# Small attention: the query's bias and scale on VectorE instead of ScalarE

### What does this kernel compute?

```python
h = _layernorm(x, ln1_g, ln1_b)
q = (h @ wq + bq).reshape(B, S, N_HEADS, dk)
k = (h @ wk + bk).reshape(B, S, N_HEADS, dk)
v = (h @ wv + bv).reshape(B, S, N_HEADS, dk)
scores = jnp.einsum('bqhd,bkhd->bhqk', q, k) / np.sqrt(dk)
attn = jax.nn.softmax(scores, axis=-1)
ctx = jnp.einsum('bhqk,bkhd->bqhd', attn, v).reshape(B, S, D)
x = x + ctx @ wo + bo
```

### What does the change do?

The query's bias and scale, an activation of ScalarE from PSUM to SBUF, becomes a `tensor_scalar` of VectorE right behind the masked key copy, ahead of the signal `d_km`. The scores wait for `d_km` where they waited for `d_qv`. ScalarE keeps the two value copies behind `d_km`, drops its wait for the scores of the step before, and the product with the values gets a wait for `d_qv` of its own.

```diff
@@ VectorE, attend @@
                     dve.scalar_tensor_tensor(km[:, (par + 1) % 2], A[1][:, P:2 * P].unsqueeze(1).broadcast_to([P, 4, P]), bk_col,
                                              const("head_in_half").unsqueeze(2).broadcast_to([P, 4, P]), ALU.add, ALU.mult)
+                    dve.tensor_scalar(qT[:, (par + 1) % 2], A[1][:, 0:P], -DK ** -0.5, bq_neg, ALU.mult, ALU.add)
                     dve.tensor_copy(direct[:, at(j + 1), :], A[1][:, 3 * P:3 * P + MOE_E].unsqueeze(1))
                     dve.drain().then_inc(d_km, 1)
@@ ScalarE, attend @@
                 if on(j + 1):
-                    wait(act, d_s, 2 * j)
                     wait(act, d_pv, j - 2)
                     wait(act, d_km, j + 2)
-                    act.activation(qT[:, (par + 1) % 2], A[1][:, 0:P], ACT.Identity, bias=bq_neg, scale=-DK ** -0.5)
                     for o in range(2):
@@ TensorE, attend @@
                 if on(j):
-                    wait(pe, d_qv, j + 1)
+                    wait(pe, d_km, j + 1)
                     for h in range(2):
...
                 if on(j - 2):
                     wait(pe, d_ctx, j - 2)
+                    wait(pe, d_qv, j - 1)
                     wait(pe, d_pts, 2 * j - 2)
```

### What did one profiled run look like?

One profiled execution on the slowest core, in us unless ns is written; L12 is line 12 of the kernel. 1 busy time (PEld: TensorE's weight loads), 2 busy tenths in 40 slices (PEclk: granted clock), 3 DMA queues, 4 the chain that ended last, 5 costly groups with the idle time before them and its releaser, 6 DMA issues.

```text
span 1824.1 us, 43570 instructions
## 1 busy us (share of the span) xinstructions
PE 1601.3 (88%) x10639; PEld 1341.8 (74%) x10640; DVE 1301.1 (71%) x3796; ACT 1150.1 (63%) x3804; POOL 953.4 (52%) x1774
## 2 busy tenths in 40 slices
PE   3999999999999968999999998789999991428887
PEld 2999999999999956776777776467777771318776
DVE  6788888888888865767777677568888875514544
ACT  0666666666666655777777774169999991025554
POOL 2455555555555522555555552047767763756555
PEclk8999999999999977999999999979999996559999
DMA  7900001000000100000000000000000003113330
GB/s 223 143 0 0 0 0 46 0 0 0 0 0 0 33 1 1 1 1 0 0 0 0 0 1 0 1 2 18 11 12 17 11 18 108 43 28 51 50 44 17
DMA packets 58342, 40.16 MB, mean 22 GB/s; under 512 B 10642, under 2 KB 54064, under 8 KB 58056
## 3 DMA queue, kind: packets, MB, share of 16 engines
q1 hardware_dynamic: 46008, 33.24, 8.3%
q0 software_dynamic: 12272, 6.22, 2.5%
HBM read 22.00 MB, written 20.11 MB: 23 GB/s over the span
## 4 chain that ended last, share of the span: by engine, by line
PE 63%; DVE 10%; issue 9%; DVEq 6%; ACT 5%; POOLq 3%; POOL 2%; SPq 1%; DMA 1%; ACTq 0%
PE bank L289 20%; PE bank L1815 7%; PE bank L1611 6%; PE bank L1635 6%; PE bank L1603 6%; PE bank L1835 3%; PE bank L1643 3%; ACT bank L1473 3%; DVE parts L1183 3%; PE bank L1827 2%; DVEq L1369 2%; DVEq L1374 2%; POOL sorted_x L723 1%; PE bank L1821 1%; POOLq L319 1%
## 5 line engine op out<-in xcount | busy, mean ns | idle before, releaser
L289 PE MATMUL bank<-parts 128*128 128x512 f32 x2304 | 599.3, 406 | 18.4 <-DVE parts L1183 4.5
L289 PEld LDWEIGHTS bank<-parts 128*128 128x128 f32 x2304 | 417.8, 190 | 145.0 <-DVE parts L1183 61.3
L636 POOL TENSOR_TENSOR parts<-arena,parts 128x512 fp32r<-128x512 f32 x128 | 164.6, 1286 | 196.9 <-ACT parts L1466 196.9
L1407 ACT ACTIVATE arena<-bank,small 128x128 f32<-128x128 f32 x512 | 179.9, 378 | 82.9 <-DVE small L1094 82.9
L1473 ACT ACTIVATE bank<-bank,vecT 128x512 f32<-128x512 f32 x256 | 169.5, 662 | 97.6 <-PE bank L289 96.3
L1516 ACT ACTIVATE arena<-bank,small 128x128 f32<-128x128 f32 x512 | 179.5, 385 | 2.2 <-DVE small L1313 2.2
L735 POOL DMA_INDIRECT out<-arena x71 | 109.7, 1546 | 82.2 <-DVE arena L1385 78.8
L1215 DVE TENSOR_TENSOR bank<-bank,arena 128x512 f32<-128x512 f32 x128 | 89.3, 698 | 81.3 <-ACT bank L1473 81.3
L1414 ACT ACTIVATE arena<-bank 128x512 f32<-128x512 f32 x128 | 76.5, 597 | 112.1 <-PE bank L289 107.2
L1570 ACT ACTIVATE arena<-bank,arena 128x128 f32<-128x128 f32 x284 | 81.0, 368 | 84.2 <-PE bank L1873 84.2
L1815 PE MATMUL bank<-arena 64*128 64x256 f32 x512 | 130.1, 410 | 1.1 <-ACT arena L1516 1.0
(11 more groups left out here) (371 smaller groups left out, 3602.9 us busy)
## 6 DMA issues: line engine op xcount, KB each, us to landing
sorted_x<-empty SPq DMA_DIRECT2D x1, 6772.5 KB, 62.4
arena<-sorted_x SPq DMA_DIRECT2D x71, 64.5 KB, 1.8
out<-big SPq DMA_DIRECT2D x16, 256.0 KB, 2.3
wide<-ids_rows SPq DMA_DIRECT2D x3, 896.0 KB, 11.0
big<-in_L_ffn_w SPq DMA_DIRECT2D x1, 2048.0 KB, 9.3
con<-in_constants SPq DMA_DIRECT2D x1, 1685.5 KB, 7.1
out<-arena POOLq DMA_INDIRECT x71
sorted_x<-wide,arena POOLq DMA_INDIRECT x64, 2.3
```

The source lines that it names most:

```text
L289: last = eng.matmul(dst, lhs[a], rhs[b], start=start and k == 0, stop=stop and k == 2)
L636: pool.tensor_tensor(hid_lo[:, c % 4], hid[:, (c // 2) % 2], hid_hi[:, c % 4].bitcast(F32), ALU.subtract).then_inc(lo_even, 1)
L1407: last = act.activation(prob[:, c, :], C[h][:, k * P:k * P + P], ACT.Exp, bias=negm[:, c:c + 1], scale=SCALE, accum_out=rsum[:, c:c + 1])
```

### What were the times without the change?

| what | before |
|---|---|
| median of 3 executions | 1825.9 us (1824.63 to 1826.64) |
| the profiled execution, its span | 1825.89 us, 1824.1 us |
| query copies of ScalarE (L1529), first and last start | 1192.8 us, 1500.5 us |
| 1220 to 1480 us: weight loads of the scores (L1815) idle until ScalarE's exponentials (L1516) end | 8.3 us, 49 times |
| the same stretch: VectorE's row minima (L1313) idle until the scores end | 0.6 us, 2 times |
| the same stretch: VectorE's key copy (L1318) idle with no releaser ("issue") | 3.4 us, 11 times, the longest 0.3 us |
| the same stretch: ScalarE's copy of the transposes (L1539) idle with no releaser | 12.8 us, 53 times; no other idle time on ScalarE |

### What was expected?

The prediction took VectorE, whose own work makes 4.86 of the 4.87 us step, to have almost no room for the new instruction: 64 x 0.15 = 10 us more, 1825.9 + 10 = 1836 us, range 1828 to 1843 us.

### What happened to the run time?

Run time stayed within half a per cent, up by 0.2%.

The changed kernel takes 1828.36 us (median of 16 executions, 1827.16 to 1829.85), the kernel before 1825.33 us beside it (16 executions, 1823.62 to 1827.29). The ratio is 1.002 with a 95% interval of 1.0013 to 1.0026: slower by 3.0 us, clear of noise, a third of the 10 us that were forecast. The profiled execution of after took 1829.8 us, its span is 1828.0 us against 1824.1 us.

The account below looks back on a forecast made before the run.

Parts of the forecast that it names:

- the growth of the looped step: Small-attention stage: VectorE's own work makes 4.86 of the 4.87 us step, so the step grows to about 5.02 us.
- the size of the new instruction: VectorE's query copy, reading 128 columns from PSUM, was estimated at 0.17 to 0.30 us.
- the step count: Small-attention stage: all 64 steps lose 0.15 us each, 10 us more in total.
- the rival's mechanism: ScalarE held the step, VectorE's gaps absorb the copy; step shrinks about 0.1 us until TensorE binds: 1819.5 us; faster: 0.17.
- the key signal comes in time: The later key signal still comes before ScalarE asks for it, as ScalarE then has 0.25 us to spare.
- the exchange of waits is worth nothing: Scores waiting for the key matrix alone gain nothing, since they start long after either signal.

### Why was the prediction half right?

**The main cause.** The change moved an instruction that holds either engine for about 0.25 us a step from ScalarE to VectorE. Of the 64 steps 48 run in a loop, four to a turn, and 16 are written out ahead of it and behind it, and the two kinds answer differently. In the looped steps VectorE has room for only about 0.10 of the 0.26 us: with the move made there alone the kernel took 1831.85 us against 1825.49 us. In the written-out steps it has room for all of it and ScalarE holds the step: with the move made there alone the kernel took 1822.11 us. The halves, +6.4 and -3.4 us, make up the 3.0 us measured. With the whole stage written out, the changed kernel took 1809.69 us and the unchanged one 1822.94 us, so the loop is what turns a gain of 13.3 us into a loss.

**Right in direction, not worked out in size: the growth of the looped step.** It was said that VectorE, busy for 108.3 of 130 us, takes 4.86 us of the 4.87 us step for itself, 4.78 us of instructions and drains and a quarter of 0.31 us for the branch, and that the step would grow by 0.15 us to 5.02 us. It grew by 0.16 us, from 19.51 to 20.14 us for four steps. But 4.86 us and a new instruction of 0.17 to 0.30 us make 5.03 to 5.16 us, so the 0.15 us lies below the forecast's own terms, and that it fits is in part luck. VectorE had more room than was said. Four new instructions hold it for 4 x 0.26 = 1.04 us a turn, and the turn grew by 0.63 us; by this estimate 0.41 us, 0.10 us a step, went into time that VectorE had spent waiting. The 4.78 us were read in a step without such a wait. The next step of the same turn has one, in the kernel before:

```profile
1359.27 0.21 DVE L1325 RECIPROCAL small<-small 128x8 f32<-128x8 f32 x1 [0.19 <-issue]
1359.47 1.29 DVE L1313 TENSOR_REDUCE small<-bank 128x4 f32<-128x512 f32 x2
1360.67 0.34 DVE L1334 TENSOR_SCALAR arena<-big,small 128x128 f32 x1
...
1363.79 0.20 DVE L1325 RECIPROCAL small<-small 128x8 f32<-128x8 f32 x1 [0.19 <-ACT arena L1516]
1364.02 1.50 DVE L1313 TENSOR_REDUCE small<-bank 128x4 f32<-128x512 f32 x2
1365.44 0.34 DVE L1334 TENSOR_SCALAR arena<-big,small 128x128 f32 x1
```

From the reciprocal to the instruction behind the two row minima it is 1.40 us in the first and 1.65 us in the second. Two of the four steps of the turn are of each kind, and after the change all are 1.39 to 1.41 us. In the loop before the change it was therefore ScalarE, which waited for no other engine, that held the step (4.88 us); the move put VectorE ahead of it.

**Occupancy and the pace.** The Trainium skill, Perfetto Trace Analysis, Identifying the Most-Contended Engine, says to find the limiting engine by the highest occupancy, and calls occupancy a fair measure of the distance to the roofline for VectorE and ScalarE. Between these two engines the loop before the change agrees: ScalarE is busy for 18.97 us of 20.14 us, VectorE for 16.84 us. The changed kernel differs: in the turn from 1350 to 1370.14 us VectorE is busy for 17.37 us, ScalarE for 18.38 us and TensorE for 19.92 us, and yet the least busy of the three sets the pace. What shows it is that ScalarE and TensorE wait for others there and VectorE does not, and that the turn takes as long, 20.15 us, when ScalarE makes its copy as well.

```profile
1350.00:1370.14 20.14, 19.92 (x169) 15.08 (x170) 17.37 (x57) 18.38 (x86) 13.77 (x37) 1.00 0.04 13
```

**Right: the size of the new instruction.** It was estimated to hold VectorE for 0.17 to 0.30 us. It is 0.34 us long, but the copy behind it starts 0.25 to 0.26 us after it (1354.11 to 1354.36 us). That an instruction's recorded length is more than the time it takes from its engine agrees with the Trainium skill, Perfetto Trace Analysis, DVE / Act Engine Instruction: the recorded window ends only when the memory has acknowledged the last write.

**Wrong: the step count.** The term 64 x 0.15 us = 10 us is the one that failed. It forecast 10 us more, 1836 us; measured were 3.0 us more, 1828.36 us. It took a loss read in the middle of the loop for the loss of all 64 steps. Only 48 steps are in the loop, and they lost 7.3 us by the trace. The other 16 are written-out code, where VectorE's step fits into 4.55 us even with the new instruction, and ScalarE's step falls by what was taken from it, from 4.81 to 4.55 us; these gained 2.6 us at the key copies and 3.4 us when they were changed alone. The trace before the change already told it: ahead of the key copy VectorE waited for TensorE, up to 0.65 us, in 6 of the 7 steps behind the loop, and in none of the 48 looped ones.

**Right in part: the rival's mechanism.** The strongest way to the other side was that ScalarE held the step and VectorE's gaps take the instruction in. ScalarE did hold the step, but the gaps are wide enough only in the written-out steps. There TensorE did not stop the gain at 0.1 us a step, as was assumed; the step of 4.55 us has the full 0.26 us of gain. The gaps of TensorE between its groups were not examined further.

**Wrong, without a price: the key signal comes in time.** It was said that the later key signal still comes before ScalarE asks for it. In the loop it does not: ScalarE waits for it about once a turn, 13 times and 4.7 us from 1220 to 1480 us, where it waited for no other engine before. Since VectorE holds the step there, this costs nothing more.

**Right: the exchange of waits is worth nothing.** The scores now wait for the key signal in place of the values' signal. With the move made in the loop alone and all waits as before, a turn takes 20.16 us; with the new waits it takes 20.14 us, and the written-out steps are 4.55 us with either. The measured times alone (-3.4 and +6.4 us for the halves, 3.0 us for the whole) would hide an effect of 1 or 2 us.

**Open.** Why VectorE's instructions stand further apart in a loop is not settled. The wider distances lie before instructions that in the loop wait for a counted value or address a row by the loop's number, where the written-out code has constants, but neither was changed by itself. ScalarE's own step is dearer in the loop as well, 4.88 against 4.82 us: its idle time ahead of the copy of the transposes is 0.24 us in the loop and 0.18 us written out, with no releaser recorded. The unchanged kernel with no loop was 2.6 us faster. With the changed kernel written out, five of the steps in the middle of the stage take 4.71 to 4.91 us in place of 4.55 us, 1.4 us together; why was not examined.

### What carries over to other kernels?

Before moving work from one engine to another, measure the start-to-start distance of one instruction on each engine with no foreign wait in it, over every step of a loop's turn and not in one of them; idle time behind drains and counted waits is not room. Do this separately for looped and written-out steps, since a loop can put another engine at the head, and multiply each loss or gain by the steps of its own kind. A move that loses in a loop may pay once the loop is unrolled: try both together.

### What did the runs show of the hardware?

- The loop costs VectorE at least 0.49 us a step in this stage: 5.04 us (20.14 / 4) against at most 4.55 us for the same instructions written out. ScalarE pays only about 0.06 us (4.88 against 4.82 us).
- Writing out all 64 steps on all engines cost little: the unchanged kernel became 2.6 us faster, near the 48 x 0.06 = 3 us of ScalarE's shorter step, though the queues that carry instructions moved 0.54 MB from 1220 to 1480 us in place of 0.09 MB.
- TensorE's recorded busy time was no bound. Written out, it is busy for 130.00 of 130 us (1220 to 1350 us) in the unchanged kernel and in the changed one, at 2.4 GHz (granted clock 1.00) in both, and still the step falls from 4.82 to 4.55 us.
